# Inverse roots of the projection's layer norm: seven steps in place of nine

### Which function is being tuned?

```python
# x: (1, 384, 384, 128) float32
z_n = _layernorm(z, norm_g, norm_b)              # over the 128 channels: (x - mu) * rsqrt(var + 1e-5) * g + b
a = _linear(z_n, Wa, ba) * sigmoid(_linear(z_n, Wga, bga))
b = _linear(z_n, Wb, bb) * sigmoid(_linear(z_n, Wgb, bgb))
x = einsum('bijd,bjkd->bikd', a, b)
x = _layernorm(x, normo_g, normo_b)
z1 = z + _linear(x, Wo, bo) * sigmoid(_linear(z_n, Wgo, bgo))
# layer 1, on z1: products with W_left, W_right, W_gate, W_eq, W_out, a sum over axis 2, one more layer norm
```

### What was edited?

The projection's three Newton steps become one third-order step and one Newton step, with the constants scaled so that they take four and three instructions. A batch takes 9 instructions in place of 11. All are on VectorE, over the same 128 x 36 tiles, in the same chain of waits and the same places from the start of a batch. The other two inverse roots of the kernel, in `finish`, are as before.

```diff
 NEWTON_STEPS = 3
-FACTOR_STEPS = 2 + 3 * NEWTON_STEPS
+ROOT_STEPS = 7
+FACTOR_STEPS = 2 + ROOT_STEPS
...
+def third_order(dve, term, root, variance, n):
+
+    if n == 0:
+        return dve.tensor_tensor(term, root, root, ALU.mult)
+    if n == 1:
+        return dve.tensor_tensor(term, term, variance, ALU.mult)
+    if n == 2:
+        return dve.scalar_tensor_tensor(term, term, -10.0 / 3.0, term, ALU.add, ALU.mult)
+    if n == 3:
+        return dve.scalar_tensor_tensor(root, term, 5.0, root, ALU.add, ALU.mult)
+    if n == 4:
+        return dve.tensor_tensor(term, root, root, ALU.mult)
+    if n == 5:
+        return dve.scalar_tensor_tensor(term, term, -27.0 / 1024.0, variance, ALU.mult, ALU.mult)
+    return dve.scalar_tensor_tensor(root, term, 9.0 / 16.0, root, ALU.add, ALU.mult)
...
-                elif n % 3 == 2:
-                    done = dve.tensor_tensor(term[:], root, root, ALU.mult)
-                elif n % 3 == 0:
-                    done = dve.scalar_tensor_tensor(term[:], term[:], -0.5, variance[:], ALU.mult, ALU.mult)
                 else:
-                    done = dve.scalar_tensor_tensor(root, term[:], 1.5, root, ALU.add, ALU.mult)
+                    done = third_order(dve, term[:], root, variance[:], n - 2)
                 done.then_inc(factor_steps, 1)
```

### What does the profiler show before the change?

The page is one execution under the profiler, slowest core; times in us unless marked ns, Lnnn a source line. Parts: engine busy times, 40 slices in busy tenths (PEclk is TensorE's granted clock), DMA queues, the critical chain, the costliest instruction groups (busy, mean ns, idle before and its releaser), DMA issues. The chain is left out here.

```text
span 1202.0 us, 18810 instructions; the slowest of 8 cores (1188.3 to 1202.0 us)
## 1 busy us (share of the span) xinstructions
PE 979.5 (81%) x5114; PEld 715.0 (59%) x5114; DVE 867.8 (72%) x2138; ACT 773.7 (64%) x1651; POOL 726.4 (60%) x774
## 2 busy tenths in 40 slices
PE   4899999989899898999989975555655649989982
PEld 2788987767677676777767742222222227767761
DVE  6888889999999999999999831111111136999997
ACT  1677778889898898988989951222222214666665
POOL 3677656777787777877778742222222235577774
PEclk8999999999999999999999989889899879999997
DMA  8476667888887888878888769999999977255522
GB/s 278 125 202 183 185 194 220 247 257 244 264 249 240 251 238 277 246 246 251 238 279 253 215 215 327 323 316 328 315 321 318 316 226 259 79 210 209 179 86 105
DMA packets 85142, 285.93 MB, mean 238 GB/s; under 512 B 9264, under 2 KB 34352, under 8 KB 75952
## 3 DMA queue, kind: packets, MB, share of 16 engines
q1 hardware_dynamic: 85040, 284.73, 77.0%
HBM read 180.88 MB, written 103.81 MB: 237 GB/s over the span
## 5 line engine op out<-in xcount | busy, mean ns | idle before, releaser
L616 POOL TENSOR_TENSOR gated_b<-linear,gate 128x512 f32<-128x512 f32 x192 | 247.8, 1291 | 124.0 <-ACT linear L559 120.3
L847 PE MATMUL ps_x<-incoming,a_turned 128*48 128x384 f32 x768 | 158.2, 554 | 107.6 <-DMA incoming<-b_scratch 107.5
L599 POOL TENSOR_TENSOR zn<-incoming,rstd 128x384 f32<-128x384 f32 x252 | 205.1, 829 | 40.9 <-DVE rstd L439 40.9
L415 DVE BATCH_NORM_STATS2 stats<-incoming 128x6 f32<-128x256 f32 x576 | 224.4, 424 | 2.3 <-DMA incoming<-z_all 2.3
L446 DVE TENSOR_TENSOR zt_low<-ps_zt,zt_high 128x512 fp32r<-128x512 f32 x288 | 196.8, 684 | 34.1 <-ACT zt_high L547 33.8
L553 ACT ACTIVATE gate<-ps_gate,bgb_col 128x512 f32<-128x512 f32 x267 | 185.8, 696 | 37.4 <-PE ps_gate L670 30.9
L798 DVE TENSOR_TENSOR raw_weights<-ps_x,raw_weights 112x384 f32<-112x384 f32 x64 | 35.7, 558 | 225.8 <-ACT x_square L813 225.8
L823 POOL TENSOR_TENSOR square_sum<-square_sum,x_square 112x384 f32<-112x384 f32 x64 | 63.8, 997 | 200.0 <-ACT x_square L813 199.6
L547 ACT ACTIVATE zt_high<-ps_zt 128x512 fp32r<-128x512 f32 x288 | 173.6, 603 | 15.9 <-PE ps_zt L662 14.4
L847 PEld LDWEIGHTS ps_x<-incoming,a_turned 128*48 128x48 f32 x768 | 58.9, 135 | 206.6 <-issue 198.1
L662 PE MATMUL ps_zt<-identity,zn 128*128 128x128 f32 x1152 | 173.2, 273 | 7.9 <-POOL zn L610 7.9
(11 more groups left out here) (155 smaller groups left out, 1964.6 us busy)
## 6 DMA issues: line engine op xcount, KB each, us to landing
incoming<-z_all SPq DMA_DIRECT2D x144, 512.0 KB, 8.9
b_scratch<-gated_b SPq DMA_DIRECT2D x71, 1024.0 KB, 6.4
incoming<-b_scratch SPq DMA_DIRECT2D x122, 576.0 KB, 13.3
gate_scratch<-own_gates SPq DMA_DIRECT2D x36, 256.0 KB, 3.1
x_scratch<-x_out SPq DMA_DIRECT2D x128, 72.0 KB, 10.4
fxt<-x_scratch SPq DMA_DIRECT2D x12, 768.0 KB, 7.3
fgate<-gate_scratch SPq DMA_DIRECT2D x12, 768.0 KB, 8.8
fz<-z_rows SPq DMA_DIRECT2D x12, 768.0 KB, 9.7
```

What stands on the lines that cost most here:

```text
L415: dve.bn_stats(stats[s % STATS_RING][:, ((g % STATS_G) * GT + t) // 2, :], z_tiles(g)[:, t:t + 2].rearrange("p t c -> p c t")).then_inc(me ...
L599: pool.tensor_tensor(zn[g % zn_ring][:, NORM_ACT:GT], z_tiles(g)[:, NORM_ACT:GT], scale, ALU.mult)\
L616: pool.tensor_tensor(to, linear[of_pool(g) % linear_slots][:], gate[g % gate_slots][:], ALU.mult)\
L847: last = pe.matmul(ps_x[m % x_ring][e * HALF_P:e * HALF_P + R, 0:L], at[:, n, d], b_raw[d % B_RING][:, n * L:(n + 1) * L], start=n == 0, s ...
```

### What were the times without the change?

| | us |
|---|---|
| kernel before, median of 3 runs | 1199.14 (1197.65 to 1199.33) |
| the profiled execution's own time | 1203.9 |
| its span, slowest core (core 5) | 1202.0 |
| spans of the 8 cores | 1188.3 to 1202.0 |
| busy in the span: TensorE / VectorE / ScalarE / GpSimd | 979.5 / 867.8 / 773.7 / 726.4 |

### What happened to the run time?

Faster: a run takes 0.94% less time than it did.

The kernel after took 1188.14 us (median of three runs, 1186.96 to 1188.96) against 1199.14 us before (1197.65 to 1199.33). The ratio is 0.9906, with a 95% interval of 0.9884 to 0.9927: 0.94% faster. One further run of each kernel, 1245.76 us (after) and 1235.46 us (before), is left out; in that of after TensorE's granted clock was 0.81 to 0.82 on every core, where it is 0.95 to 0.96 in the others.

The account below looks back on a forecast made before the run. The prediction took VectorE to bound the projection's steady stretch. It summed 0.32 us in each of 27 batches, 8.6 us, and 1 us at the start to a 9.6 us gain: 1189.5 us, range 1174 to 1197.

Parts of the forecast that it names:

- VectorE bounds the projection's steady stretch: In the projection's steady stretch VectorE is the fullest engine, 96.28 of 100 us, TensorE at 91.90, so VectorE sets the time.
- A batch's roots are a burst that starves TensorE, and afterwards the two catch up: In each projection batch the roots burst on VectorE while TensorE starves; what leaves the burst leaves the batch's time.
- The instructions that vanish are the two cheap ones at the end, not two of mean price: In each batch's root chain the first nine keep their places; the last two, of 0.20 and 0.18 us, vanish in effect.
- the mean price of 0.55 us each: Rival price for the two removed root instructions: gain 30 us, time about 1170 us; chance one in five.
- 0.32 us per batch in 27 batches, 8.6 us: Behind the roots, low part and statistics begin 0.32 us earlier per batch; 27 of 32 batches are VectorE-bound: 8.6 us.
- 1 us more for the start, where the first roots stand in the way of the first product: At the kernel's start the first roots delay the first product; fewer instructions there gain 1 us more.
- The long instructions are held up by GpSimd: Among a batch's roots, one took 0.98 us and ended within 0.1 us of a GpSimd product, taken as holding it.
- The last ones are cheap because GpSimd is waiting for these roots: At the end of a batch's roots the last three take 0.18 to 0.20 us because GpSimd then waits for them.
- The strongest way to a slower time: Earlier roots end GpSimd's pause; two or three cheap steps take 0.98 us: about 0.4 us net more per batch, 1210 us.
- The later stages begin that much earlier and are otherwise the same: The stages behind the projection are untouched and begin earlier by the projection's gain, 9.6 us in all.

### Why was the prediction right?

The kernel was forecast at 1189.5 us and took 1188.1: 11.0 us gained where 9.6 were forecast. **The main cause: in the projection VectorE sets the time of a batch of nine groups, and the last two of its eleven small root instructions (those that make the inverse roots) delayed the work behind them by 0.33 us. Without them the batch's period fell from 18.82 to 18.49 us.** Putting two such instructions back at the end brought the period back to 18.83 us and the kernel to 0.9986 (0.9955 to 1.0016) of the kernel before. It is their time on VectorE that counts and not the later release of GpSimd behind them: with the two back, and GpSimd released ahead of them, the period was 18.87 us. The time and most of the steps came out as forecast; one step held only in part, and one small term was too small.

- *VectorE bounds the projection's steady stretch.* Right. It stayed at 96 of 100 us busy while TensorE went from 91.9 to 93.8. With GpSimd's products cut to an eighth of their elements, which freed VectorE of its long small instructions, TensorE was busy 100 of 100 us, and the two instructions were worth nothing in a steady batch: it took 16.50 or 16.56 us, by the core, with nine as with eleven.
- *A batch's roots are a burst that starves TensorE, and afterwards the two catch up.* Right, in a mild form: TensorE was busy 7.26 of the 8.32 us in which the roots were made, and 10.03 of the 10.50 us behind them. After the change it was not busy for 0.34 us less in a batch, for the same 17.3 us of work.
- *The instructions that vanish are the two cheap ones at the end, not two of mean price.* Right, and the step that carried the sum. The first nine kept their places and their durations; the ninth began 7.24 us into the batch after and 7.21 before. At the mean price of 0.55 us each, which the prediction gave one chance in five, the gain would have been 30 us. A mean over one line of the program hid places worth 0.2 us and places worth 0.95.
- *0.32 us per batch in 27 batches, 8.6 us.* Right in size: the 26 periods from the sixth batch start to the last took 491.0 us before and 482.1 after, 8.9 us, in the mean over the eight cores.
- *1 us more for the start, where the first roots stand in the way of the first product.* Somewhat small: the first five periods, those of the kernel's own rows among them, took 166.2 us before and 164.7 after, 1.5 us. The first period alone gave 0.6 us of it; the rest came from periods of own rows, which the prediction had at nothing. It does not come from the meeting with GpSimd alone, as 1.2 us of it stayed with GpSimd's work cut short. Which wait gave it was not tried. The two terms and the sum of 9.6 compare with 10.2 us at the start of the last batch; the 0.8 us from there to 11.0 is inside the scatter of the cores.
- *The long instructions are held up by GpSimd.* Right. In the steady stretch of the profiled core after the change, 163 of 242 root instructions took over 0.25 us, and every one of them began during a GpSimd instruction and ended 0.04 to 0.06 us behind it; the other 79 took 0.17 to 0.19 us. With GpSimd's products cut short one such instruction went from 848 to 182 ns in the mean. The Trainium skill has this in "SBUF — State Buffer", section "Who interferes with whom": a VectorE instruction with two inputs in SBUF contends with a GpSimd instruction that reads SBUF, and what they share is an exclusive lock. The trace agrees: the held ones with two inputs read both from SBUF, and the low part `zt_low`, which has one of its two in PSUM, took 683 ns in the mean and 690 ns with GpSimd's products cut short.
- *The last ones are cheap because GpSimd is waiting for these roots.* This step held only in part. Before the change GpSimd did pause about 1.5 us in each steady batch while the last three ran, and none of the last two was held in any batch of any core. But with GpSimd released ahead of two added instructions at the end, these still took 0.20 and 0.22 us in the steady batches, because they fell just ahead of and at the very end of its 0.84 us normalisation. The pause mattered in few batches: 17 of the 512 added instructions took 0.95 to 1.17 us, one of them in the fifteenth batch of every core. So the last ones are cheap by their place against GpSimd's instructions, and the pause keeps that place safe when a batch runs late. The forecast did not hang on this, since the change took the two away and left that place alone.
- *The strongest way to a slower time, two or three cheap steps held once the roots come earlier.* It did not come: the last two of the nine took 0.95 and 0.17 us in the same places as before. What it feared can happen: with two instructions added at the end and GpSimd released ahead of them, the kernel was slower than before by 0.28% (0.14% to 0.42%), and one batch on every core had its last instruction held and 1.1 us long.
- *The later stages begin that much earlier and are otherwise the same.* Right within the scatter of the cores: 10.2 us of the 11.0 are there at the start of the last batch, in the mean over the eight cores.

### What carries over to other kernels?

Price an instruction that is to go by what the work right behind it gains in the timeline, at its own place in the chain; the mean of its group mixes places. Where VectorE and GpSimd both work from SBUF, look for small VectorE instructions that take 0.18 us in one place and 0.95 in another, as here. Moving such an instruction past a GpSimd instruction, or making GpSimd's instruction shorter, may be worth more than taking two cheap ones away: here two cost 0.33 us per batch, and with GpSimd's products cut short the records of a batch's nine root instructions fell from 4.6 to 1.6 us in sum and the batch from 18.49 to 16.56 us. That cut leaves seven eighths of both products out and frees GpSimd as well, so it bounds what could be won and does not price a real change; moving an instruction was not tried. Such a gain ends where the next engine takes over, here TensorE at 16.5 us per batch.

### What did the runs show of the hardware that was not expected?

A small VectorE instruction cost less than its record says where nothing held it and the next one did not wait for it: after the change the record of the last root instruction is 0.17 us long, and the next instruction begins 0.10 us behind its start. Where the next one is the next step of the chain, it began 0.21 us behind (512.14 to 512.35 before the change). A held one cost nearly all of its record: the last but one root instruction after the change began at 502.87, its record is 0.95 us, and the next instruction began 0.87 us behind it.

Even a single-input instruction was held: the guess from the bits (a `tensor_scalar` with one SBUF input, 128 x 36) took 0.63 us, to 0.04 us behind the end of a GpSimd product, and 0.17 us at the same place of the batch with GpSimd cut short. The statistics, with one SBUF input as well, kept 0.40 to 0.46 us in the steady stretch. "SBUF — State Buffer" of the Trainium skill, section "Who interferes with whom", names `tensor_scalar` among the operations that can enter a mode with both ports, in which they contend with GpSimd; which mode it ran in, no run here shows.

The meeting of the two engines repeats from batch to batch: after the change the instruction held for 0.95 us at 502.87 was held for 0.94 us at 521.35, one batch later, and the last one behind it took 0.17 and 0.18 us.
